# Starting a second attention layer's projections beside the tail of the first layer

## The edit

For layer 2 the prologue is taken apart and interleaved by hand. The tokens of groups 0 to 2 are normalised during the first layer's last group into the buffer `sw` (`staged`). Projections, splits and norms of these groups stand between the steps of the last tail. ScalarE reads k and q from PSUM itself and copies v; GpSimd does the two subtractions of the query split. The working buffers `qf`, `qr`, `kf`, `kr`, `sqq`, `sqk` are doubled. The window is now the first 32 keys in place of the last 32, so that its scores can be taken group by group, in other PSUM banks. The shifts are turned and stored in two halves, each with eight stores, and the first half is all that the first query group waits for; the keys of groups 0 to 2 are loaded ahead of those of group 3. The removed functions stand above and are mostly left out here.

```diff
+HALVES = 2
+SHIFTS_DONE = (SHIFT_STORES, SHIFT_STORES * (1 + HALVES))
...
-        sqq = Pb[:, 0, :]
-        sqk = Pb[:, 1, :]
-        qf = Pb[:, 2, :]
-        qr = Pb[:, 3, :]
-        kf = Pb[:, 4, :]
-        kr = Pb[:, 5, :]
+        sqq, sqk, qf, qr, kf, kr = [[Pb[:, i + SLOTS * n, :] for n in range(2)] for i in range(SLOTS)]
+        staged = sw[:, :].rearrange("p (t d) -> p t d", d=D)
+        half_parts = mtflat[:, S * 2:S * 2 + SHIFTS].rearrange("p (u s n) -> p u s n", u=HALVES, s=3)
+        half_turned = mtflat[:, S * 3:S * 3 + SHIFTS].rearrange("p (u s q) -> p u s q", u=HALVES, s=3)
...
+            def store_keys(a, g):
+                cols = slice(g * QG, (g + 1) * QG)
+                sp.wait_ge(s_ks, GROUPS * a + g + 1)
+                for slot in range(SLOTS):
+                    src = Ks[:, K_PART[slot], cols] if K_PART[slot] < 2 else Lo[:, 1, cols]
+                    sp.dma_start(kd_[a][:, slot, cols], src).then_inc(s_kd, 16)
+
+            def store_queries(a, g):
+                cols = slice(g * QG, (g + 1) * QG)
+                sp.wait_ge(s_qs, GROUPS * a + g + 1)
...
-            def load_k(a, hq):
-                sp.wait_ge(s_kd, ROW_STORES * (a + 1))
+            def load_k(a, hq, first=0, last=GROUPS):
+                sp.wait_ge(s_kd, ROW_STORES * a + 16 * SLOTS * last)
                 if a:
                     sp.wait_ge(s_qk, LUNITS - (QUADS - 1 - hq) * (GUNITS // QUADS))
                 js = slice(2 * hq, 2 * hq + 2)
+                cols = slice(first * QG, last * QG)
                 rows = kd_[a].rearrange("(j hx d) s n -> hx (d s) j n", hx=2, d=DH)
                 for hx in range(2):
-                    sp.dma_start(KA[64 * hx:64 * hx + KQ, js, :], rows[hx][:, js, :]).then_inc(s_ka[min(hq, 1)], 16)
-
...
+            def turn_half_shifts(u):
+                sp.wait_ge(s_ms, 2 + u)
+                sp.dma_start_transpose(half_turned[:, u], half_parts[:, u].rearrange("p s n -> p (s n)")
+                                       ).then_inc(s_mst, 16)
+
+            def store_half_shifts(u):
+                sp.wait_ge(s_mst, 16 * (2 + u))
+                for t in range(P // H):
+                    sp.dma_start(md[1].rearrange("h s (u t q) -> u t h s q", u=HALVES, q=P)[u, t],
+                                 half_turned[t * H:(t + 1) * H, u]).then_inc(s_md, 16)
...
-            store_parts(1)
-            load_k(1, 0)
+                    reload_shifts(0, g, care[g].qa)
+            for g in range(GROUPS - 1):
+                store_keys(1, g)
+                store_queries(1, g)
+            load_k(1, 0, 0, GROUPS - 1)
             load_q(GROUPS, 0, shifts=False)
-            store_shifts(1)
+            turn_half_shifts(0)
+            store_keys(1, GROUPS - 1)
+            store_half_shifts(0)
+            load_k(1, 0, GROUPS - 1)
+            load_q(GROUPS, 0, rows=False)
+            store_queries(1, GROUPS - 1)
+            turn_half_shifts(1)
+            load_q(GROUPS, 1)
+            store_half_shifts(1)
             sp.wait_ge(s_flag, 2)
             fine = sp.value_load(fli[0:1, GROUPS:GROUPS + 1], min_val=0, max_val=1)
             with sp.If(fine == 0):
-                sp.wait_ge(s_md, SHIFT_STORES * 2)
+                sp.wait_ge(s_md, SHIFTS_DONE[1])
+                for hh in range(PASSES):
+                    sp.wait_ge(s_qa[hh], 64 * (GROUPS + 1))
                 careful(1, list(range(GROUPS)), care[GROUPS])
-            load_q(GROUPS, 0, rows=False)
-            load_k(1, 1)
-            load_q(GROUPS, 1)
-            for hq in range(2, QUADS):
+                reload_shifts(1, 0, care[GROUPS].md)
+            for hq in range(1, QUADS):
                 load_k(1, hq)
...
+            def query_rest(g):
+                G = GROUPS + g
+                pool.wait_ge(s_qf, G + 1)
+                pool.wait_ge(s_round, 4 * G + 2)
+                nc.gpsimd.tensor_tensor(qr[g % 2], qf[g % 2], Qs[:, 0, g * QG:(g + 1) * QG], ALU.subtract
+                                        ).then_inc(s_rest_q, 1)
+
+            def query_low(g):
+                pool.wait_ge(s_round, 4 * (GROUPS + g) + 4)
+                pool.wait_ge(s_rest_q, g + 1)
+                nc.gpsimd.tensor_tensor(Lo[:, 0, g * QG:(g + 1) * QG], qr[g % 2], Qs[:, 1, g * QG:(g + 1) * QG],
+                                        ALU.subtract).then_inc(s_qs, 1)
+
+            for i in range(2):
+                pool.wait_ge(s_mt[i], 16 * TILES // 2)
+            query_rest(0)
+            query_low(0)
+            query_rest(1)
             guess(3, EARLY, TILES)
+            query_low(1)
             guess(4, EARLY, TILES)
+            for g in range(2, GROUPS):
+                query_rest(g)
+                query_low(g)
...
+            def second_tokens(g):
+                act.wait_ge(s_xt_ps, GROUPS + g + 1)
+                nc.scalar.activation(xT[:, g * QG:(g + 1) * QG], X[:, 0, :], ACT.Identity, scale=colb[:, 4:5],
+                                     bias=colb[:, 5:6]).then_inc(s_xT, 1)
+
+            def second_keys(g):
+                G = GROUPS + g
...
+                act.wait_ge(s_k_ps, G + 1)
+                if g >= 2:
+                    act.wait_ge(s_rest, 2 * GROUPS + g - 1)
+                    act.wait_ge(s_kn_ps, G - 1)
+                nc.scalar.activation(kf[g % 2], Sp[:, 1, :], ACT.Copy).then_inc(s_kf, 1)
+                nc.scalar.activation(Ks[:, 0, cols], Sp[:, 1, :], ACT.Copy).then_inc(s_round, 1)
+                nc.scalar.activation(sqk[g % 2], Sp[:, 1, :], ACT.Square).then_inc(s_sqk, 1)
+
+            def second_queries(g):
+                G = GROUPS + g
+                cols = slice(g * QG, (g + 1) * QG)
+                act.wait_ge(s_q_ps, G + 1)
+                if g >= 2:
+                    act.wait_ge(s_rest_q, g - 1)
+                nc.scalar.activation(qf[g % 2], Sp[:, 0, :], ACT.Copy, scale=SCALE).then_inc(s_qf, 1)
+                nc.scalar.activation(Qs[:, 0, cols], Sp[:, 0, :], ACT.Copy, scale=SCALE).then_inc(s_round, 1)
+                nc.scalar.activation(sqq[g % 2], Sp[:, 0, :], ACT.Square, scale=SCALE).then_inc(s_sqq, 1)
+
+            def second_values(g):
+                act.wait_ge(s_v_ps, GROUPS + g + 1)
+                nc.scalar.activation(VA[:, g * TPG:(g + 1) * TPG, :, 0:DH],
+                                     Sp[:, 2, :].rearrange("p (t h d) -> p t h d", t=TPG, h=H), ACT.Copy
+                                     ).then_inc(s_va, 1)
+
+            def second_middles(g):
+                cols = slice(g * QG, (g + 1) * QG)
+                act.wait_ge(s_rest, 2 * GROUPS + g + 1)
+                nc.scalar.activation(Ks[:, 1, cols], kr[g % 2], ACT.Copy).then_inc(s_round, 1)
+                act.wait_ge(s_rest_q, g + 1)
+                nc.scalar.activation(Qs[:, 1, cols], qr[g % 2], ACT.Copy).then_inc(s_round, 1)
...
+            second_tokens(0)
+            for g in range(GROUPS):
+                second_keys(g)
+                second_queries(g)
+                second_values(g)
+                if g < GROUPS - 2:
+                    second_tokens(g + 1)
+                second_middles(g)
+                if g == GROUPS - 2:
+                    second_tokens(g + 1)
+            act.wait_ge(s_qs, 2 * GROUPS)
             attention(1)
...
+            def second_turn(g):
+                pe.wait_ge(s_xg, GROUPS + g + 1)
+                if g:
+                    pe.wait_ge(s_xT, GROUPS + g)
+                else:
+                    pe.wait_ge(s_exp, FIRST_EXP[1])
+                for tt in range(TPG):
+                    last = nc.tensor.transpose(X[:, 0, tt * P:(tt + 1) * P], staged[:, g * TPG + tt, :], ident[:, :])
+                last.then_inc(s_xt_ps, 1)
+
+            def second_keys(g):
+                G = GROUPS + g
+                pe.wait_ge(s_xT, G + 1)
+                if g:
+                    pe.wait_ge(s_sqk, G)
+                mm(Sp[:, 1, :], w_k[:, 1, :], xT[:, g * QG:(g + 1) * QG], start=True, stop=True).then_inc(s_k_ps, 1)
+
+            def second_queries(g):
+                G = GROUPS + g
+                if g:
+                    pe.wait_ge(s_sqq, G)
+                mm(Sp[:, 0, :], w_q[:, 1, :], xT[:, g * QG:(g + 1) * QG], start=True, stop=True).then_inc(s_q_ps, 1)
+
+            def second_values(g):
+                if g:
+                    pe.wait_ge(s_va, GROUPS + g)
+                for tt in range(TPG):
+                    last = mm(Sp[:, 2, tt * P:(tt + 1) * P], xT[:, g * QG + tt * P:g * QG + (tt + 1) * P],
+                              w_v[:, 1, :], start=True, stop=True)
+                last.then_inc(s_v_ps, 1)
+
+            def second_norms(g):
+                G = GROUPS + g
+                pe.wait_ge(s_sqq, G + 1)
+                query_norms(g, g % 2)
+                pe.wait_ge(s_sqk, G + 1)
+                if g:
+                    pe.wait_ge(s_kn, G)
+                mm(X[0:H, 1, :], hmask[:, :], sqk[g % 2], start=True, stop=True).then_inc(s_kn_ps, 1)
+
```

(203 more changed lines are left out.)

303 lines of the change are left out of this document (122 added, 181 removed).

## The program it belongs to

```python
x = x + _L0_attn_ref(_layernorm(x), wq, bq, wk, bk, wv, bv, wo, bo, wqi, bqi, wki, bki)

def _msa(x, w_qkv, w_proj):                      # the second layer's attention, n = 2048 in the timed data
    qkv = (x @ w_qkv).reshape(b, n, 3, H, DK)
    q, k, v = ...                                # each (b, H, n, 16)
    attn = softmax(einsum('bhnd,bhmd->bhnm', q, k) / sqrt(DK))
    y = einsum('bhnm,bhmd->bhnd', attn, v)
    return y.reshape(b, n, d) @ w_proj

def _L0_ffn_ref(x, ...):
    x = x + _msa(_layernorm(x, ln1_w, ln1_b), w_qkv, w_proj)
    x = x + _moe_mlp(_layernorm(x, ln2_w, ln2_b), gate_w, gate_b, w1, w2)
    return x
```

## Baseline

| what | value |
|---|---|
| median of 3 runs | 1389.76 us |
| the profiled execution's own time | 1392.31 us |
| its span in the profile | 1390.6 us |
| TensorE busy | 1188.4 us (85%) |
| ScalarE busy | 1022.7 us (74%) |
| VectorE busy | 505.3 us (36%) |
| GpSimd busy | 81.9 us (6%) |
| last exp of layer 1 ends, first exp of layer 2 starts | 710.66 and 797.27 us |

### Its profile

How to read it: one execution, slowest core, us unless ns; L and a number is a source line. 1 busy time by engine, 2 the same in 40 slices (tenths; PEclk the granted TensorE clock), 3 DMA queues, 4 the chain that set the end, 5 groups by cost and what they waited for, 6 DMA issues and landing times.

```text
span 1390.6 us, 27573 instructions
## 1 busy us (share of the span) xinstructions
PE 1188.4 (85%) x11383; PEld 330.9 (24%) x11384; DVE 505.3 (36%) x2077; ACT 1022.7 (74%) x968; POOL 81.9 (6%) x94
## 2 busy tenths in 40 slices
PE   4842699999999999999967499999999999998257
PEld 2310122222222222222224111121112112211157
DVE  5899288517860687020027400010001003100424
ACT  2300588888889888999944099999999998997034
POOL 2100000000000000010000000000000001000366
PEclk9955699999999999999978689999999999999579
DMA  2742101101120012000004490000000000000040
GB/s 72 208 76 42 29 17 32 29 15 17 29 32 15 17 29 32 15 2 2 2 1 143 107 271 13 1 13 1 13 13 1 13 1 13 1 0 1 34 120 30
DMA packets 85076, 52.34 MB, mean 38 GB/s; under 512 B 42878, under 2 KB 81600, under 8 KB 84934
## 3 DMA queue, kind: packets, MB, share of 16 engines
q1 hardware_dynamic: 82886, 47.24, 14.9%
q0 software_dynamic: 2048, 3.16, 0.7%
HBM read 22.11 MB, written 19.81 MB: 30 GB/s over the span
## 4 chain that ended last, share of the span: by engine, by line
PE 61%; issue 17%; DVE 11%; ACT 7%; POOL 2%; DMA 2%; SPq 0%; POOLq 0%; DVEq 0%; ACTq 0%
PE Po L887 25%; PE SX L864 16%; ACT Pb L684 7%; PE SX L873 7%; PE Po L789 3%; DVE cand L1280 3%; PE SX L1045 2%; PE Po L1055 1%; PE Po L899 1%; PE SX L772 1%; POOL sorted_tokens L622 1%; DVE sw L1266 1%; DVE cand L1289 1%; DVE top L1288 1%; DVE Mq L1293 1%
## 5 line engine op out<-in xcount | busy, mean ns | idle before, releaser
L684 ACT ACTIVATE Pb<-SX 128x1024 f32<-128x1024 f32 (+1 forms) x854 | 959.3, 1206 | 215.2 <-PE SX L873 158.8
L887 PE MATMUL Po<-Pb,VA 128*9 128x512 f32 x4096 | 538.9, 598 | 6.6 <-DVE OT L1380 4.7
L864 PE MATMUL SX<-QA,KA 51*128 51x512 bf16 x2048 | 406.5, 388 | 35.5 <-ACT Pb L684 21.4
L1380 DVE COPY OT<-Po 128x512 f32<-128x512 f32 x32 | 22.1, 692 | 583.6 <-PE Po L887 550.2
L864 PEld LDWEIGHTS SX<-QA,KA 51*128 51x128 bf16 x2048 | 94.5, 93 | 518.6 <-ACT Pb L684 427.2
L1280 DVE MAX8 cand<-sw 128x8 f32<-128x32 f32 x1024 | 122.7, 198 | 2.2
L873 PE MATMUL SX<-MT,masking 32*32 32x512 bf16 x4096 | 112.5, 388 | 0.6 <-issue 0.6
L887 PEld LDWEIGHTS Po<-Pb,VA 128*9 128x9 f32 x4096 | 61.4, 88 | 173.2 <-issue 161.9
L578 POOL TENSOR_TENSOR rs<-ve,mhalf 128x12 f32<-128x12 f32 (+2 forms) x7 | 14.6, 2084 | 1200.4 <-DVE ve L1102 1200.4
L696 ACT ACTIVATE attT<-SX,colb 128x128 f32<-128x128 f32 x24 | 10.9, 457 | 64.9 <-PE SX L1037 64.9
L1266 DVE SCALAR_TENSOR_TENSOR sw<-Po,xy 128x512 f32<-128x512 f32 x48 | 33.2, 692 | 66.2 <-PE Po L789 63.0
(11 more groups left out here) (182 smaller groups left out, 628.8 us busy)
## 6 DMA issues: line engine op xcount, KB each, us to landing
KA<-k_rows SPq DMA_DIRECT2D x16, 384.0 KB, 11.7
QA<-q_rows SPq DMA_DIRECT2D x32, 192.0 KB
k_rows<-Ks SPq DMA_DIRECT2D x40, 128.0 KB, 1.8
q_rows<-Qs SPq DMA_DIRECT2D x40, 128.0 KB, 1.8
MT<-in_w SPq DMA_DIRECT2D x16, 256.0 KB, 6.9
sorted_tokens<-Mq SPq DMA_DIRECT2D x2, 1536.0 KB, 11.6
KA<-sorted_tokens SPq DMA_DIRECT2D x8, 384.0 KB, 6.4
xy<-in_x SPq DMA_DIRECT2D x4, 256.0 KB, 3.8
```

The lines of the kernel that those rows point to most:

```text
L684: nc.scalar.activation(Pb[:, u % WRING:u % WRING + w, :], SX[:, u % RING:u % RING + w, :], ACT.Exp).then_inc(s_exp, 1)
L864: last = mm(SX[:, u % RING, :], KA[rows, j, kt * P:(kt + 1) * P], QA[rows, j, :], start=True, stop=a == 1, skip_group_check=True)
L887: last = mm(Po[32 * R:32 * R + VW, 0, :], VA[:, BLOCKS * g4 + rr, 4 * hq + R, :], Pb[:, (4 * m + R) % WRING, :], start=(r == 0), stop=(r = ...
```

## Timing with the edit

The edit saved 1.5% of the run time.

The changed kernel takes 1369.02 us (median of 4 runs, 1368.22 to 1370.77) against 1390.03 us for the kernel before in the same sessions (1387.97 to 1391.01): 21.0 us less, ratio 0.9849 with a 95% interval of 0.9836 to 0.9863. The profiled spans are 1367.1 and 1390.6 us.

The account below looks back on a forecast made before the run. Between the layers it took latency of a chain, no engine full, as the bound. First score near 777 instead of 796.2, 19 us off the path, with the exp stream unchanged, gave 1371 us, range 1364 to 1380.

Parts of the forecast that it names:

- The bound: Between the layers: latency of a chain through PE, VectorE, ScalarE and the DMA queue, no engine full; exp stream behind unchanged.
- Projections off the path: Second layer's prologue: behind 738, two groups' projections with sixteen window maxima take 27 to 30 us in place of 48.
- The tail would end 4 to 5 us later: First layer's tail: four PE steps between its links at clock 0.66 delay its end 4 to 5 us.
- How many groups move: Second layer's projections: three of four groups move ahead of 732.4 us, at about 7.5 us a group.
- The shift path: Last maximum near 767 to first score near 777: half the shifts suffices, eight stores issue at 766 to 772.
- The last link: End of the shift path: first score starts 2.1 us behind the issue of the reloaded shifts' load, as before.
- The way to end slower: Other window keys give a worse shift, the bound fails, the exact branch adds over 700 us: about 2080 us; slower 0.03.

## Afterwards

### Why the prediction was right, and where it missed

**Main cause.** The 21.0 us come from two things that nearly add. First, the projections of two of the second layer's four groups now run beside the tail and beside the 12.5 us in which VectorE makes the last tokens ready (722.6 to 735.2 us). Before, PE stood idle for 9.4 us there. With this overlap undone, and the half shifts, the work on ScalarE and GpSimd and the laced windows kept, the kernel took 1380.9 us in place of 1369.0, and the first score came 12.5 us later. Second, the first query group waits for half of the softmax shifts, whose way through the DMA queue starts while the last windows are still worked. With the shifts in one piece the kernel took 1379.3 us (four executions from 1375.6 to 1379.9), and the first score came 8.4 us later. With both undone it took 1390.4 us, a ratio of 0.9996 (0.9986 to 1.0006) to the kernel before.

**The bound.** The prediction said that between the layers the kernel waits for a chain of steps while no engine is full, and that the change acts there and not on the attention behind it. Right. The first score moved from 796.2 to 773.8 us, and the kernel behind it is shorter by only 1.1 us.

**Projections off the path.** The prediction put the point from which two groups' projections and the sixteen window maxima are still to do at 738 us, and 27 to 30 us behind it, to a last window maximum near 767. Measured: the last tokens were staged at 735.2, then 28.9 us, to 764.1. The 28.9 us were right. What was off is the term ahead of it, in two parts that partly cancel (4 to 5 us forecast against none, none against about 3), and that is luck:

- *The tail would end 4 to 5 us later, for the PE steps put between its links.* This is the term that was mis-sized. The residual was added at 722.6 us against 723.0 before. The estimate added the steps at the clock of the old tail, 0.66; but with them in place the granted clock was 1.00 in the whole tail. The tail's own six PE steps took 4.3 us in place of 6.7 us; its output projection took 1.16 us, and 2.08 us before and with the tail run first. An estimate from these: the steps put between took about 2 us from the tail, and the clock gave 2.3 us back.
- *The staging was later for another reason.* From residual to staged tokens it took 12.5 us, where before the same work took about 9.3 us, up to the transpose at 732.4. The prediction had no term for this. The first of GpSimd's two powers was issued 1.9 us after its input was ready, as it stood behind a query subtraction (727.32 against 725.44), where before it was issued 0.1 us after. One tiny VectorE step took 1.17 us in place of 0.17. A key-norm maximum of 0.68 us stood between VectorE's steps. So the work beside the statistics was not free: it cost about 3 us, against the 15 us that two groups took before.

**How many groups move.** The prediction said that three of the four projection groups move ahead of 732.4 us, and then counted two as still to do behind 738. The two statements do not fit each other, and the first was wrong: only groups 0 and 1 were projected by then, group 2's keys at 738.96 us. The sum used two and so came out right.

Nor is it the work between the tail's steps that pays. With the tail run first and the groups behind it the kernel took 1371.0 us, 2.0 more than the changed one, with GpSimd's powers ahead of its query splits as well. Nearly all of the overlap's gain lies beside the statistics and the staging. Work beside the tail mostly makes PE reach its idle stretch sooner: in the changed kernel it stood idle for 6.4 us up to 736.4, behind a window maximum that VectorE took only after the last staging. The intricate order, beside the tail, brings 1 to 2 us.

**The shift path.** The prediction was 10 us from the last maximum to the first score, measured 9.7, against 15.6 before. It gave the mechanism: half of the shifts suffices, and its stores stand behind the last keys' stores. But what these stores waited for was not the keys' stores, whose last was issued by 762.6 us; it was the transpose of the half, which landed at 763.95. Its words that the stores shrink less were too weak: measured by undoing it, this is 8.4 us of the first score against 12.5 for the overlap. About 2 us of it are the order in the queue: with the last queries' stores moved behind the whole shifts the first score came 6.3 us later in place of 8.4.

The chain of the changed kernel shows that the halves did not free the path of that queue:

```profile
755.70 1.83 DMA q_rows<-Mq
...
757.64 0.44 SPq L471
...
758.13 5.82 DMA MT<-MT
...
763.96 0.63 SPq L454
...
768.44 1.82 DMA shift_rows<-MT
...
770.28 0.28 SPq L480
...
770.61 1.91 DMA QA<-shift_rows
772.51 1.29 issue
```

The first half was split at 751.7 us, but its transpose was issued at 758.1, behind twelve stores and four loads, and took 5.8 us. The whole chain from 750.4 to 772.5 runs through DMA issues and landings. The window maxima and the bound's flag (769.5) end inside it and no longer set the end.

The last link is one that the prediction did not name. It took the first score 2.1 us behind the issue of the shift rows' load, as before; measured are 3.5 us, as PE started 1.3 us after those rows had landed. The profile names no releaser for these 1.3 us. In the run that put the tail first it does, and it is the load of the last group's keys: it was issued at 770.3 us, behind the same eight shift stores, and took 3.3 us to land, 0.4 us before the first score. In the changed kernel this load was issued at 769.7 us. So with the halves in place the last keys' load most likely sets the first score; no run moved that load ahead of the shift stores.

**The way to end slower,** a failed bound with the other window keys, did not occur: no exact branch shows in the trace. That is why the windows could be laced; the lacing itself gained little. With the windows last, on the old keys, the kernel took 1370.2 us.

**The forecast.** 1371 us was given and 1369.0 measured: 19 us off the path expected, 22.4 measured at the first score. Of the 3.2 us by which the first score came earlier than forecast (773.8 against 777), 2.9 are at the last window maximum and 0.3 behind it.

### What to carry to other kernels

Fill the idle stretch in which one engine works through a serial chain (statistics, a power, staging) before lacing work between the links of a chain that already alternates between engines: here the first gave 11.3 us of the first score and the second 1.2. Where a result goes through memory to become an operand, ask how much of it the first consumer needs, and put its stores on the queue ahead of what is needed later. Undo each part alone and all together, and look at more than the total. Here the two parts undone together gave back the whole 21 us, so nothing is left for the third part, work moved to ScalarE and GpSimd with laced windows. Its trace says more: it brought the last window maximum 3.5 us forward and lost 4.5 us in the DMA queue behind it.

### What the runs showed of the hardware

- Short work between waits cost less than its own time here, as TensorE's granted clock stayed up with it. The tail took 10.8 us with 7.7 us of PE work per 13 us at a clock of 0.74, and 10.8 us with 11.8 us of work at 1.00.
- A VectorE instruction can stand still while GpSimd works. A `tensor_scalar` of 128x4 (0.17 us elsewhere) took 1.17 us, from 728.82 to 729.99, beside a GpSimd subtraction from 728.81 to 729.96; four staging instructions beside such a subtraction took 2.09 us in place of 1.11 in the tail-first run. The page "SBUF — State Buffer" of the Trainium skill (section "Who interferes with whom") says that GpSimd and some VectorE forms hold a shared pair of ports exclusively, so that the second fully blocks. The trace agrees: the ends lie 0.03 us apart. The other way round, in the run without overlap, GpSimd's subtraction beside a row of VectorE subtractions and products took 3.92 us in place of 1.15.
- The DMA transpose of the shifts took 2.8 us as a whole with little else on the queues (the kernel before), but 5.8 us for half the columns just behind two key loads and two query loads, 5.6 to 6.0 us in the three other kernels with halves, and 4.3 us for the whole in the run with both parts undone. No run varied its neighbours alone.
